# Four graph layers on 8 cores: every engine's order and every PSUM bank planned anew

## The chip, the cores and the metric

One Trainium2 chip, 8 cores, each with the same program on its own eighth of the batch (8 of 64 graphs). Nothing passes between the cores. The time is device microseconds of the slowest core. A core has TensorE (PE in the rows, its weight loads PEld), VectorE (DVE), ScalarE (ACT), GpSimd (POOL) and SyncE (SP), which here only issues transfers. Each runs its own queue in order and waits on semaphores.

## The reference

The input is x (64, 128, 256) and adj (64, 128, 128). Four residual layers follow each other, each on `h = relu(layernorm(x))`:

```python
# L0: weight = adj*exp(q k^T); x += (weight/rowsum) @ value
# L1: A*exp(leaky_relu(sj + si)), row-normalised; x += relu(sum_k T^k h Wk[k] + bk[k]), k = 0..2
# L2: softmax over axis 1 of leaky_relu(Wh1 + Wh2^T) where adj > 0.5; x += elu(att @ Wh)
# L3: w = softmax over nodes of sum((q k^T)/8 * adj); x += w * v
```

## The kernel before

Eight graphs of a core are worked as 4 pairs (`p` = 0..3, `j` = 0, 1 the graph in the pair). The four layers of a pair follow each other, and the pairs are staggered, so that while TensorE works on one pair the other engines prepare the next. Nodes lie on partitions; h has to be turned (`do_turn0` to `do_turn3`, transposes through `ident`) before it can be multiplied by weights. Most products are made in three parts, to keep precision: operands are split in an upper part (`_hi`, `_upper`, written by ACT) and a rest (`_lo`, `_rest`, written by DVE as a difference). So a product `do_X_hi` waits for ACT, and `do_X_lo` for DVE. The weights are split likewise by `do_upper_*` and `do_lower_*`; the key-query weights are first multiplied together on TensorE (`do_key_query_weights`).

All orders are written out by hand: every engine's block is a list of `do_...(p, j)` calls with `wait_ge` between them, and each PSUM tile has its bank from a table at the head. Nothing else sets the order. The first part of TensorE's list is 13 warm-up products (`do_warm_up(13)`, 128x512 on ones), then the key-query weights and 4 more single ones, then layer 0 of pairs 0 and 1. Two more single warm-up products stand between products of layer 0.

Names of the first stage: `do_stat0`, `do_aggr0` (DVE), `do_rstd0`, `do_norm0_1` (POOL), `do_norm0_0` (DVE) normalise; `do_turn0` turns; `do_hi0`, `do_h0` (ACT), `do_lo0` (DVE) take it from PSUM; `do_keyq_hi/lo` multiply by the key-query weights and `do_val0_hi/lo` by the value weights; `do_score0`, `do_exp0`, `do_att0` (POOL), `do_att0_up`, `do_att0_rest`, `do_mix0` are the attention; `do_xb` (POOL) adds the value bias to x; `do_attention1` and `do_attention2` are eight tiny passes each that make two columns of weights for layers 1 and 2 (they need `load_wt`). `do_lower_attention1` is DVE's difference of the first. `do_penalty` (DVE) makes the mask.

Names of the last stage: pair 3 is worked graph by graph (`...f` functions); `do_v_hi/lo` are its last value products; `do_sum3f` and `do_sum3` the softmax sums; `do_outv` (DVE) writes y for pairs 2 and 3, `do_out` (POOL) for pairs 0 and 1; `do_store` on SP issues eight stores of 128 KB.

The body of the engines' blocks calls the functions below.

## Time and profile before

| | us |
|---|---|
| median of 3 runs (lowest, highest) | 101.21 (100.36, 101.41) |
| the profiled execution, device time | 99.97 |
| its slowest core, span (core 3) | 98.2 |
| spans of all 8 cores | 96.0 to 98.2 |
| busy: PE, PEld, DVE, ACT, POOL | 91.3, 83.9, 66.1, 60.2, 48.4 |

The span runs from the first to the last instruction of a core; 1.8 us of the device time lie around the longest span. A row of a timeline gives start and duration of a group; matmuls overlap in the pipeline, so their cost is the distance of the starts, not the duration. The line numbers in rows are those of the kernel before; L68 is the line of the helper that issues all split products, and the tiles tell them apart: `h_hi,w_hi` with 256 columns is `do_keyq_hi`, `w_hi,h_hi` with 258 columns `do_val0_hi`, `do_hop2_hi` or `do_wh_hi`, with 512 `do_hop10_hi`, with 384 `do_vqk_hi`.

### The profile page before, as it was taken

How to read it: one execution, taken by the hardware profiler on the slowest of the kernel's cores; microseconds unless marked ns; L12 is line 12 of the kernel's file. 1: busy time of each engine (PE TensorE's matmuls, PEld its weight loads, DVE VectorE, ACT ScalarE, POOL GpSimd, SP SyncE). 2: the span in 40 equal slices, each digit the busy share in tenths (PEclk: the TensorE clock that was granted, in tenths of full speed). 3: DMA queues.
4: the chain of work that ended last, by engine and by line, in shares of the span. 5: the costliest groups of instructions: out<-in, count | busy, mean ns of one | idle time of the engine just before them, and what ended most of it. 6: DMA issues, size and time to landing. Idle time of an engine off the chain costs nothing.

```text
span 98.2 us, 1815 instructions; the slowest of 8 cores (96.0 to 98.2 us)
## 1 busy us (share of the span) xinstructions
PE 91.3 (93%) x605; PEld 83.9 (85%) x605; DVE 66.1 (67%) x239; ACT 60.2 (61%) x187; POOL 48.4 (49%) x92
## 2 busy tenths in 40 slices
PE   3999889999999999999999999999999999989930
PEld 3788779999999899898899998988899898978920
DVE  2323695587996783958565771295969698898960
ACT  5000623469992674745418968579999999855500
POOL 3164259738999956377653254202352742712400
PEclk9999975589999999999999999999999999999995
DMA  2979999820000000000000000000000000030044
GB/s 40 290 158 296 238 274 326 271 104 0 0 0 0 3 10 0 0 0 0 0 0 0 7 0 0 0 0 0 0 7 0 3 0 0 0 103 7 7 149 171
DMA packets 4294, 6.05 MB, mean 62 GB/s; under 512 B 438, under 2 KB 2748, under 8 KB 4284
## 3 DMA queue, kind: packets, MB, share of 16 engines
q1 hardware_dynamic: 4284, 5.92, 21.6%
q8 instruction: 5, 0.08, 0.4%
q14 instruction: 5, 0.04, 0.1%
HBM read 4.87 MB, written 1.05 MB: 60 GB/s over the span
## 4 chain that ended last, share of the span: by engine, by line
PE 58%; POOL 10%; DVE 9%; ACT 9%; DMA 7%; SPq 2%; issue 1%; ACTq 0%
PE psum L68 33%; DMA w_all<-weights_in 7%; PE psum L1097 6%; PE psum L1212 2%; PE psum L1151 2%; PE psum L1197 2%; POOL w_lo L494 2%; PE psum L1162 2%; DVE y L1827 2%; POOL att_rest L443 2%; DVE x L1794 2%; PE psum L1273 2%; PE psum L1228 2%; PE psum L1157 1%; POOL x L436 1%
## 5 line engine op out<-in xcount | busy, mean ns | idle before, releaser
L68 PE MATMUL psum<-w_hi,h_hi 128*128 128x258 f32 (+4 forms) x84 | 27.3, 339 | 0.1
L68 PE MATMUL psum<-w_lo,h_hi 128*128 128x258 f32 (+4 forms) x84 | 25.6, 318 | 0.0
L68 PE MATMUL psum<-w_hi,h_lo 128*128 128x258 f32 (+4 forms) x84 | 20.0, 325 | 0.0
L68 PEld LDWEIGHTS psum<-w_hi,h_hi 128*128 128x128 f32 x84 | 16.4, 196 | 1.1 <-DVE x L1790 0.2
L68 PEld LDWEIGHTS psum<-w_lo,h_hi 128*128 128x128 f32 x84 | 16.5, 196 | 0.5
L68 PEld LDWEIGHTS psum<-w_hi,h_lo 128*128 128x128 f32 x84 | 13.5, 197 | 0.3 <-DVE h_lo L1774 0.2
L1103 PE MATMUL psum<-ones_r 128*128 128x512 f32 x19 | 7.6, 557 | 1.6 <-DVE val_upper L1659 1.6
L1103 PEld LDWEIGHTS psum<-ones_r 128*128 128x128 f32 x19 | 5.3, 286 | 2.7 <-DVE val_upper L1659 1.6
L436 POOL TENSOR_TENSOR x<-x,value_bias 128x512 f32<-128x512 f32 x4 | 5.1, 1276 | 3.0 <-DVE value_bias L1694 2.2
L483 POOL TENSOR_SCALAR leaky<-leaky,suminv 128x128 f32<-128x128 f32 x8 | 2.9, 370 | 6.3 <-DVE suminv L1786 6.1
L654 ACT ACTIVATE w_hi<-w_all 128x514 fp32r<-128x514 f32 x1 | 0.6, 634 | 7.8 <-DMA w_all<-weights_in 7.8
L463 POOL TENSOR_SCALAR alpha<-alpha,rowinv 128x128 f32<-128x128 f32 x8 | 2.9, 369 | 4.6 <-DVE rowinv L1749 4.4
L439 POOL TENSOR_TENSOR att<-att,adjT 128x256 f32<-128x256 f32 x4 | 3.1, 781 | 3.8 <-ACT att L678 3.8
L1740 DVE TENSOR_TENSOR hop_rest<-psum,hop_upper 128x512 fp32r<-128x512 f32 x4 | 2.8, 690 | 3.3 <-ACT hop_cols L690 3.3
L1151 PE MATMUL psum<-h,keyq_sb 128*128 128x128 f32 x32 | 4.9, 291 | 0.0
L1761 DVE SCALAR_TENSOR_TENSOR x<-psum,x 128x256 f32<-128x256 f32 x8 | 3.4, 419 | 2.2 <-PE psum L1097 2.2
L479 POOL TENSOR_TENSOR rstd<-squares,minus_half 128x2 f32<-128x2 f32 x4 | 2.8, 696 | 4.2 <-ACT y L725 4.2
L1757 DVE TENSOR_TENSOR hop_rest<-psum,hop_upper 128x512 fp32r<-128x512 f32 x4 | 2.7, 687 | 3.0 <-ACT hop_upper L709 3.0
L1097 PE MATMUL psum<-hop_upper,transT_upper 128*128 128x256 f32 x16 | 4.8, 297 | 0.0
L68 PE MATMUL psum<-h_hi,w_hi 128*128 128x256 f32 x16 | 4.3, 300 | 0.5 <-DVE w_lo L1667 0.5
L1698 DVE BATCH_NORM_STATS2 stats<-x 128x6 f32<-128x256 f32 x8 | 3.0, 415 | 2.5 <-DMA x<-x_in 2.5
L471 POOL TENSOR_TENSOR rstd<-squares,minus_half 128x2 f32<-128x2 f32 x4 | 2.8, 701 | 3.6 <-ACT y L717 3.6
(187 smaller groups left out, 280.4 us busy)
## 6 DMA issues: line engine op xcount, KB each, us to landing
x<-x_in SPq DMA_DIRECT2D x4, 256.0 KB, 6.2
y_out<-y SPq DMA_DIRECT2D x8, 128.0 KB, 2.0
w_all<-weights_in SPq DMA_DIRECT2D x1, 770.0 KB, 9.5
w_all<-weights_in SPq DMA_DIRECT2D x1, 642.0 KB, 10.3
w_setup<-setup_in SPq DMA_DIRECT2D x2, 262.5 KB, 4.3
adjT<-adjT_in SPq DMA_DIRECT2D x4, 128.0 KB, 8.3
w_turned<-turned_in SPq DMA_DIRECT2D x2, 256.0 KB, 8.3
adj<-adj_in SPq DMA_DIRECT2D x4, 128.0 KB, 9.5
```

The source lines that it names most:

```text
L68: last = pe.matmul(out, a, b, start=(start and n == 0), stop=(stop and n == len(steps) - 1), skip_group_check=seeded)
L436: last = pool.tensor_tensor(x[:, p], x[:, p], value_bias[:, 0:1, :].broadcast_to([P, G, D]), ALU.add)
L439: last = pool.tensor_tensor(att0[:, p], att0[:, p], adjT[:, p], ALU.mult)
L463: last = pool.tensor_scalar(alpha[:, p, j], alpha[:, p, j], rowinv1[:, p, j:j + 1], 1.0, ALU.mult, ALU.mult)
L471: last = pool.tensor_tensor(rstd2[:, p], squares2[:, p], minus_half[:, :], ALU.pow)
L479: last = pool.tensor_tensor(rstd3[:, p], squares3[:, p], minus_half[:, :], ALU.pow)
L483: last = pool.tensor_scalar(att2[:, p, j], att2[:, p, j], suminv2[:, p, j:j + 1], 1.0, ALU.mult, ALU.mult)
L1097: last = pe.matmul(out, a[:, p, j], b[:, p, j], start=False, stop=(a is transT_rest), skip_group_check=True)
L1103: last = pe.matmul(warm[:, :], ones_r[:, :], ones_r[:, 0:1].broadcast_to([P, 2 * D]), start=True, stop=True)
L1151: last = pe.matmul(score0(p)[:, j], keyq_sb[:, p, c, N * j:N * (j + 1)], h0[:, p, c, N * j:N * (j + 1)], start=(c == 0), stop=(c == C - 1))
L1698: last = vec.bn_stats(stats0[:, p, j], x[:, p, j])
L1761: last = vec.scalar_tensor_tensor(x[:, p, j], hop10(p)[:, j, D:2 * D], 0.0, x[:, p, j], ALU.max, ALU.add, accum_out=total2[:, p, j:j + 1])
```

## The change

The work is the same but for two more warm-up products (8 single ones in place of 6). The order of nearly all calls on all five engines is new, and so are nearly all banks; the waits follow the new order (the semaphores `negmean0`, `val0_out`, `hop2_up` and `colrstd3f` are new, `hop_biases` is gone). Loads are issued in the same order; the stores are not.

```diff
-SMALL0_BANK = 5
-VBIAS_BANK = 4
+SMALL0_BANK = 3
+VBIAS_BANK = 3
...
-            pe.wait_ge(s_constants, 3)
+            pe.wait_ge(s_constants, 2)
             do_warm_up(13)
             pe.wait_ge(s_load_setup[0], 16)
             do_key_query_weights(0)
+            pe.wait_ge(s_pool_constants, 4)
             pe.wait_ge(s_load_setup[1], 16)
+            do_value_rows()
+            pe.wait_ge(s_norm0_0, 1)
+            do_turn0(0, 0)
+            pe.wait_ge(s_norm0_1, 1)
+            do_turn0(0, 1)
             do_key_query_weights(1)
...
+            do_score0(0, 0)
+            do_score0(0, 1)
+            pe.wait_ge(s_keyq_out, 2)
+            do_score0(1, 0)
+            do_score0(1, 1)
+            do_warm_up(1)
+            pe.wait_ge(s_load_wt[1], 16)
+            do_attention2()
+            pe.wait_ge(s_exp0, 4)
+            do_keyq_hi(2)
...
+            do_turn1(1, 1)
+            do_warm_up(1)
+            pe.wait_ge(s_x1, 8)
+            pe.wait_ge(s_norm1, 5)
+            do_turn1(2, 0)
+            do_warm_up(1)
...
             sync.wait_ge(s_out, 1)
+            do_store(0, 0)
             do_store(0, 1)
-            do_store(0, 0)
+            sync.wait_ge(s_out, 2)
+            do_store(1, 1)
+            do_store(1, 0)
             sync.wait_ge(s_outv, 1)
+            do_store(3, 0)
+            sync.wait_ge(s_outv, 2)
+            do_store(3, 1)
+            sync.wait_ge(s_outv, 3)
             do_store(2, 0)
+            sync.wait_ge(s_outv, 4)
             do_store(2, 1)
```

ACT at the start of the program, before: the first two rows are `do_upper_v0` (from the loaded weights `w_all`) and `do_upper_kq` (from PSUM), the third `do_hi0(0)`.

```order
L654 ACT_TABLE_LOAD
L654 ACTIVATE w_hi<-w_all 128x2x257
L650 ACTIVATE w_hi<-psum 128x2x257
L658 ACTIVATE h_hi<-psum 128x512
L662 ACTIVATE h0<-psum 128x512
L667 ACTIVATE keyq_sb<-psum,vectors 128x256 x2
L798 ACTIVATE w_hi<-psum 128x2x2
```

ACT at the same place, after:

```order
L665 ACT_TABLE_LOAD
L665 ACTIVATE h_hi<-psum 128x512
L657 ACTIVATE w_hi<-psum 128x2x257
L661 ACTIVATE w_hi<-w_all 128x2x257
L669 ACTIVATE h0<-psum 128x512
L665 ACTIVATE h_hi<-psum 128x512
L682 ACTIVATE val0_upper<-psum 128x2x256
```

`do_hi0(0)` and `do_upper_kq` now stand ahead of `do_upper_v0`, which waits for a load; `do_keyq_out(0)`, fourth to fifth before, is behind the split of the hop weights.

PE behind its first key-query product, before: `h_lo,w_hi` is `do_keyq_lo(0)`, the 128x8 row `do_bias_sums`, the 128x2 rows (four calls of two passes) `do_attention1`.

```order
L68 MATMUL psum<-h_lo,w_hi 128x256 x4
L1120 MATMUL psum<-w_setup,ones_r 128x8
L68 MATMUL psum<-w_hi,h_hi 128x258
L68 MATMUL psum<-w_lo,h_hi 128x258
L68 MATMUL psum<-w_hi,h_hi 128x258
L68 MATMUL psum<-w_lo,h_hi 128x258
L1273 MATMUL psum<-w_setup,w_turned 128x2 x4
L68 MATMUL psum<-w_hi,h_hi 128x258
L68 MATMUL psum<-w_lo,h_hi 128x258
L68 MATMUL psum<-w_hi,h_hi 128x258
L68 MATMUL psum<-w_lo,h_hi 128x258
L68 MATMUL psum<-w_hi,h_lo 128x258 x4
```

PE at the same place, after (it begins inside `do_keyq_hi(0)`):

```order
L68 MATMUL psum<-h_hi,w_lo 128x256
L68 MATMUL psum<-h_hi,w_hi 128x256
L68 MATMUL psum<-h_hi,w_lo 128x256
L68 MATMUL psum<-w_hi,h_hi 128x258
L68 MATMUL psum<-w_lo,h_hi 128x258
L68 MATMUL psum<-w_hi,h_hi 128x258
L68 MATMUL psum<-w_lo,h_hi 128x258
L68 MATMUL psum<-w_hi,h_lo 128x258 x2
L1140 MATMUL psum<-ident,normed 128x128 x4
L68 MATMUL psum<-w_hi,h_hi 128x258
```

The value products and the turning of pair 1 now come straight behind `do_keyq_hi(0)`; `do_keyq_lo(0)` and `do_attention1` come later, behind `do_keyq_hi(1)`.

DVE at the end of the program, before: `y<-` is `do_outv`, twice for pair 2, then once each for (3, 0) and (3, 1).

```order
L1842 TENSOR_REDUCE negmax3<-psum 128x1
L1827 SCALAR_TENSOR_TENSOR y<-psum,soft3,x 128x256 x2
L1850 TENSOR_TENSOR colrstd3<-expcol3,rstd3 128x1
L1853 RECIPROCAL suminv3<-psum 128x1
L1846 TENSOR_TENSOR shift3<-w3,negmax3 128x1
L1857 TENSOR_TENSOR soft3<-colrstd3,suminv3 128x1
L1850 TENSOR_TENSOR colrstd3<-expcol3,rstd3 128x1
L1827 SCALAR_TENSOR_TENSOR y<-psum,soft3,x 128x256
L1853 RECIPROCAL suminv3<-psum 128x1
L1857 TENSOR_TENSOR soft3<-colrstd3,suminv3 128x1
L1827 SCALAR_TENSOR_TENSOR y<-psum,soft3,x 128x256
```

DVE at the same place, after:

```order
L1879 TENSOR_TENSOR soft3<-colrstd3,suminv3 128x1
L1837 TENSOR_TENSOR colrstd3<-expcol3,rstd3 128x2
L1848 SCALAR_TENSOR_TENSOR y<-psum,soft3,x 128x256
L1840 RECIPROCAL suminv3<-psum 128x2
L1879 TENSOR_TENSOR soft3<-colrstd3,suminv3 128x1
L1844 TENSOR_TENSOR soft3<-colrstd3,suminv3 128x2
L1848 SCALAR_TENSOR_TENSOR y<-psum,soft3,x 128x256 x3
```

The last three rows of work are now `do_outv(3, 1)`, `do_outv(2, 0)` and `do_outv(2, 1)`, with nothing small between them.

## Rows read from the trace of the kernel before

**Rows 1.** The page, part 1: busy us (share), instructions.
```profile
PE 91.3 (93%) x605; PEld 83.9 (85%) x605; DVE 66.1 (67%) x239; ACT 60.2 (61%) x187; POOL 48.4 (49%) x92
```

**Rows 2.** All cores: span, mean granted clock.
```profile
core 2: 97.3 us, clock 0.996
...
core 3: 98.2 us, clock 0.951
...
core 5: 96.0 us, clock 0.994
```

**Rows 3.** Stretches of core 3: length, busy of PE, PEld, DVE, ACT, POOL, granted clock, DMA.
```profile
16.00:20.00 4.00, 4.00 (x19) 4.00 (x20) 1.61 (x9) 1.61 (x5) 3.21 (x7) 0.50 0.91 269
...
24.00:60.00 36.00, 35.94 (x270) 33.75 (x269) 25.41 (x74) 23.04 (x65) 23.50 (x43) 1.00 0.01 1
...
60.00:84.00 24.00, 23.93 (x162) 21.64 (x161) 17.25 (x76) 22.11 (x84) 9.16 (x20) 1.00 0.01 1
...
84.00:97.00 13.00, 9.78 (x69) 8.64 (x67) 10.38 (x47) 5.76 (x21) 3.43 (x4) 0.94 0.22 75
```

**Rows 4.** PE in order of time, core 3: start, us, group, idle before.
```profile
1.59 5.57 PE L1103 MATMUL psum<-ones_r 128*128 128x512 f32 x13 [1.59 <-DVE val_upper L1659]
...
10.27 0.95 PE L1115 MATMUL psum<-w_setup 128*128 128x1 f32 x8
...
11.69 0.39 PE L68 MATMUL psum<-h_hi,w_hi 128*128 128x256 f32 x1 [0.47 <-DVE w_lo L1667]
...
13.22 1.00 PE L68 MATMUL psum<-h_lo,w_hi 128*128 128x256 f32 x4 [0.32 <-DVE h_lo L1711]
...
17.88 1.06 PE L68 MATMUL psum<-w_hi,h_lo 128*128 128x258 f32 x4
```

**Rows 5.** PE in order of time, core 2.
```profile
22.74 0.71 PE L1151 MATMUL psum<-h,keyq_sb 128*128 128x128 f32 x4 [0.89 <-ACT keyq_sb L667]
...
23.90 0.39 PE L1157 MATMUL psum<-val_upper,att_upper 128*128 128x258 f32 x1 [0.44 <-POOL att_rest L443]
...
25.75 0.36 PE L68 MATMUL psum<-h_hi,w_hi 128*128 128x256 f32 x1
```

**Rows 6.** PE in order of time, core 5.
```profile
18.35 0.39 PE L68 MATMUL psum<-h_hi,w_hi 128*128 128x256 f32 x1 [0.75 <-ACT h_hi L658]
...
24.65 0.37 PE L68 MATMUL psum<-h_hi,w_hi 128*128 128x256 f32 x1
```

**Rows 7.** ACT in order of time, core 3.
```profile
9.79 0.63 ACT L654 ACTIVATE w_hi<-w_all 128x514 fp32r<-128x514 f32 x1 [7.79 <-DMA w_all<-weights_in]
...
10.33 0.58 ACT L650 ACTIVATE w_hi<-psum 128x514 fp32r<-128x514 f32 x1
...
14.69 0.84 ACT L667 ACTIVATE keyq_sb<-psum,vectors 128x256 f32<-128x256 f32 x2 [0.89 <-DVE vectors L1678]
```

**Rows 8.** DVE in order of time, core 3.
```profile
10.94 0.69 DVE L1667 TENSOR_TENSOR w_lo<-psum,w_hi 128x514 fp32r<-128x514 f32 x1
...
12.49 0.68 DVE L1711 SCALAR_TENSOR_TENSOR h_lo<-psum,h_hi 128x512 fp32r<-128x512 f32 x1
...
14.90 1.13 DVE L1877 CAST hop_bias<-hop_rows 32x256 fp32r<-32x256 f32 x1
```

**Rows 9.** The chain that ended last: start, us, what.
```profile
34.07 2.63 PE psum L68 x22
...
45.00 0.22 PE psum L1177 x2
```

**Rows 10.** DVE in order of time, core 3, the end.
```profile
85.01 1.52 DVE L1794 SCALAR_TENSOR_TENSOR x<-normed,x 128x256 f32<-128x256 f32 x1
...
92.28 0.87 DVE L1827 SCALAR_TENSOR_TENSOR y<-psum,soft,x 128x256 f32<-128x256 f32 x2
...
94.62 0.48 DVE L1827 SCALAR_TENSOR_TENSOR y<-psum,soft,x 128x256 f32<-128x256 f32 x1
```

**Rows 11.** POOL in order of time, core 3, the end.
```profile
84.97 1.29 POOL L487 TENSOR_TENSOR y<-y,x 128x512 f32<-128x512 f32 x1 [0.61 <-ACT y L766]
```

**Rows 12.** SP queue in order of time, core 3: the last stores.
```profile
95.44 0.94 SPq L358 DMA_DIRECT2D y_out<-y  x2
```

More of the change, by code:

```diff
@@ L556, in _ @@
             pool.wait_ge(s_rstd1, 1)
-            do_norm1(0, 0)
             do_norm1(0, 1)
@@ L560, in _ @@
             do_att0(2)
+            do_norm1(0, 0)
             pool.wait_ge(s_att0_up, 3)
             do_att0_rest(2)
+            pool.wait_ge(s_exp0, 8)
+            do_att0(3)
             pool.wait_ge(s_aggr1, 4)
@@ L831, in _ @@
             do_h0(1)
-            act.wait_ge(s_att0, 1)
-            do_att0_up(0)
+            act.wait_ge(s_keyq_lo, 1)
+            do_keyq_out(0)
             act.wait_ge(s_keyq_lo, 2)
@@ L871, in _ @@
             do_kbias(3)
-            act.wait_ge(s_keyq_lo, 4)
-            do_keyq_out(3)
+            act.wait_ge(s_turn1, 2)
+            do_hi1(0)
+            act.wait_ge(s_kbias, 4)
+            act.wait_ge(s_score0, 8)
+            do_exp0(3, 0)
+            do_exp0(3, 1)
+            act.wait_ge(s_att0, 4)
+            do_att0_up(3)
             act.wait_ge(s_hop2_lo, 2)
@@ L1346, in _ @@
             do_keyq_lo(2)
-            pe.wait_ge(s_exp0, 4)
-            do_keyq_hi(3)
-            pe.wait_ge(s_val0_rest, 2)
             do_val0_hi(2, 0)
+            pe.wait_ge(s_att0_rest, 1)
+            pe.wait_ge(s_weights_lower, 6)
+            do_mix0(0, 1)
+            do_val0_lo(2, 0)
+            do_mix0(0, 0)
+            pe.wait_ge(s_h0, 3)
+            do_turn0(3, 0)
+            do_turn0(3, 1)
             pe.wait_ge(s_keyq_out, 3)
@@ L1353, in _ @@
             do_score0(2, 1)
-            do_val0_lo(2, 0)
             do_val0_hi(2, 1)
-            pe.wait_ge(s_x1, 2)
+            pe.wait_ge(s_x1, 1)
+            pe.wait_ge(s_hi0, 4)
+            do_val0_hi(3, 1)
+            do_val0_lo(2, 1)
+            pe.wait_ge(s_lo0, 4)
+            do_val0_lo(3, 1)
+            do_keyq_hi(3)
+            do_keyq_lo(3)
             pe.wait_ge(s_att0_rest, 2)
+            pe.wait_ge(s_h0, 4)
+            do_mix0(1, 1)
+            pe.wait_ge(s_exp0, 6)
@@ L1374, in _ @@
-            do_keyq_lo(3)
-            pe.wait_ge(s_lo1, 1)
-            do_hop2_hi(0, 0)
-            do_hop2_lo(0, 0)
+            pe.wait_ge(s_keyq_out, 4)
+            do_score0(3, 0)
+            pe.wait_ge(s_norm1, 2)
+            pe.wait_ge(s_x1, 3)
+            do_turn1(0, 0)
+            do_turn1(0, 1)
+            do_score0(3, 1)
             pe.wait_ge(s_att0_rest, 3)
             do_mix0(2, 0)
+            do_mix0(2, 1)
+            pe.wait_ge(s_hi1, 1)
+            pe.wait_ge(s_val0_rest, 4)
@@ L1391, in _ @@
+            pe.wait_ge(s_x1, 6)
+            pe.wait_ge(s_att0_rest, 4)
+            do_mix0(3, 1)
+            do_mix0(3, 0)
+            pe.wait_ge(s_hop2_rest, 1)
             do_sjrow(0, 0)
             do_sjrow(0, 1)
-            do_score0(3, 1)
-            pe.wait_ge(s_hop2_rest, 1)
             do_hop10_hi(0, 0)
-            do_hop10_lo(0, 0)
-            pe.wait_ge(s_exp0, 8)
+            pe.wait_ge(s_norm1, 4)
+            pe.wait_ge(s_leaky1, 2)
+            do_turn1(1, 0)
+            do_turn1(1, 1)
@@ L1980, in _ @@
             do_stat1(0, 1)
-            vec.wait_ge(s_x1, 2)
-            do_stat1(0, 0)
+            vec.wait_ge(s_hi0, 4)
+            do_lo0(3)
             vec.wait_ge(s_stat1, 1)
             do_aggr1(0, 1)
+            do_stat1(0, 0)
             vec.wait_ge(s_stat1, 2)
             do_aggr1(0, 0)
+            vec.wait_ge(s_val0_out, 3)
+            do_val0_rest(2)
             vec.wait_ge(s_mix0, 4)
```

1166 lines of the change are left out of this document (562 added, 604 removed).

## The prediction

> **What bounds the kernel now.** I read the page's busy shares first: PE is busy 93% of the span, no other engine above 67% [rows 1]. The stretches then say where PE is the bound: from 24 to 84 us it is busy in all but 0.14 of 60 us [rows 3], and its starts lie at a fixed distance (22 products of 258 columns in 2.63 us are 0.12 us each; two turning passes in 0.22 us are 0.11 each [rows 9]). A busy PE need not be PE at its pace, so I also laid the distance of every two starts beside the usual one for that shape. From 24 to 60 us next to nothing is lost on any core, from 60 to 84 about 1 us, from 84 on another 1, and most of the waits stand before 24 us: on core 2 0.89 us for `do_keyq_out` and 0.44 for `do_att0_rest` [rows 5], on core 5 0.75 for `do_hi0` [rows 6], on core 3 0.47 for the key-query weights' rest and 0.32 for `do_lo0(0)` [rows 4]. A change of order cannot take away products. It can only close such waits, start earlier and end sooner behind the last product.
>
> The Trainium skill (Perfetto Trace Analysis, Identifying the Most-Contended Engine) would judge TensorE's headroom by the share of its weight loads and not by that of its products. Here that share is 85% [rows 1], which would leave 14.3 us of headroom against the waits of some 5 us that the distances of the starts show; I go by the latter, as the distances inside a run of products did not once fall below the usual ones.
>
> Core 3 is the slowest, 98.2 us against 97.3 on core 2 and 96.0 on core 5, and its mean granted clock is 0.951 against 0.996 and 0.994 [rows 2]. The cause stands in the stretch of 16 to 20 us: clock 0.50, the lower level of 1.2 GHz [rows 3], where products of 258 columns lie 0.21 us apart (four in the group of [rows 4]). Ahead of it PE had 0.9 us of one-column passes and the two waits of 0.47 and 0.32 [rows 4]. The lower level lasts from 14.3 to 20.7 us, 6.4 us, so 3.2 us of product time are lost, but the span only loses 0.9 against core 2, since the waits that core 2 has at 22 to 24 us [rows 5] are swallowed.
>
> **The start.** What stands ahead of the first key-query product is the same set: 13 warm-up products, eight passes for the key-query weights, turning of pair 0, value rows, 4 warm-up products, eight one-column passes. PE had done them at 11.0 us on core 3 and then waited for the weights' rest [rows 4]. On ACT the load's split (0.63 us, from the landing at 9.79) stood ahead of the split of the key-query weights [rows 7], and DVE followed at 10.94 [rows 8]. Now neither waits for the load: the key-query weights are complete near 9.1, ACT's 0.5 gives 9.65, DVE's 0.65 gives 10.3, before PE comes. PE itself starts up to 0.3 earlier, as it waits for two of the first memsets and not for three (it began at 1.59 [rows 4]). So the first product starts at 10.7, against 11.69 on core 3.
>
> **From there to pair 2's key-query products**, PE alone, with 0.12 per product and the waits where another queue is later: `do_keyq_hi(0)` to 11.7, six value products to 12.4; `do_norm0_0(1)` stands on DVE behind the statistics of pairs 2 and 3, for which the last x lands near 12, and I put it at 12.75, a wait of 0.35; turning, values, bias sums, `do_keyq_hi(1)` to 15.1, `do_attention1` (eight tiny passes, 0.9 as in [rows 4]) to 16.0, `do_keyq_lo(0)` and eight value products to 17.45. Then it waits for `do_lower_attention1`: DVE has `do_val0_rest(0)`, norm, penalty and the 1.13 us cast of the hop bias [rows 8] ahead of it and comes near 17.9, a wait of 0.45. `do_lo0(1)` (0.68 [rows 8]) behind it costs 0.4 more. 19.3 after the rests, 20.05 after a turning, a rest and a warm-up product; `do_keyq_out(0)` (0.84 [rows 7]) is there by 19.9, so nothing is waited for. Sixteen score passes of 0.11 and a warm-up product end at 22.1, `do_attention2` at 23.0, and `do_keyq_hi(2)` waits for pair 1's exponentials until 23.2. Waits in all: 1.4 us.
>
> Before, this same call (256 columns, `h_hi,w_hi`) started at 25.75 on core 2 and 24.65 on core 5 [rows 5, 6]. That is 2.55 and 1.45 us gained. By then the new order has done `do_attention2` (0.8) more, but not the six products of `do_mix0(0)` (0.72) and four turning passes of pair 3 (0.44): 0.35 back. Net 2.2 on core 2 and 1.1 on core 5. A walk leaves out some of the collisions between DVE and POOL, so for the core that ends last I take 1.9 and keep 1.1 to 2.4.
>
> **The middle.** Two warm-up products more stand at `do_turn1` of pairs 1 and 2: 2 x 0.23 = +0.47, as real products stand behind them; if PE would have waited for `do_norm1` there anyway they cost nothing. Turnings between products cost only their own 0.11, so their grouping is worth nothing. For the waits from 24 us on I have no reason on either side: on core 3 the distances of the starts show about 1.5 us of them up to 84 us before, and all of them hang on orders of ACT and DVE that are new. I take the same sum and keep a gain of 1.0 and a loss of 1.0 as bounds. Keeping DVE and POOL apart has one clear place: DVE's `do_x3` took 1.52 us, not 0.42, beside POOL's `do_out(0)` [rows 10, 11], and PE then waited about 0.45; it is inside that bound.
>
> **The end.** Before, the last product was a softmax sum, then reciprocal, `do_soft3f` and `do_outv(3, 1)` (0.48, from 94.62 to 95.10 [rows 10]). SP was behind by then: pair 1's two stores stood between, the last two issues run from 95.44 to 96.38 [rows 12], and the span ended at 98.2, 3.1 us behind the last y. Now pair 1's stores come first, and three `do_outv` (0.4 each by [rows 10]) follow the last value product. From the last product's end: 1.3 for the three y, 2.5 from the last y (3.1 less the backlog of 0.8, plus 0.2 for issues of 0.47 against y's every 0.4), 3.8 in all against 4.15 before. I take -0.3, with 0 and -0.6 as bounds.
>
> **The sum.** For core 2, which shows what core 3 would be without the lower clock: 97.3 - 1.9 + 0.47 + 0 - 0.3 = 95.6. The profiled execution took 99.97 with a longest span of 98.2, so 1.8 lie around it: 97.4, that is 2.6 below its own time. That execution lies under all three timed ones (100.36 to 101.41), which likely had more of such low stretches; I carry the difference to the median: 101.21 - 2.6 = 98.6. Were the timed ones freed of theirs altogether, it would be 97.4 less the gain bounds.
>
> **The rivals.** (a) The forecast, no core with a low stretch that matters: 98.6, 0.50. (b) **The lower clock stays on some core.** For it: PE still has 0.9 us of one-column passes just ahead of the first product and tiny passes at 15 and 22. Against it: between 10.7 and 15 us there are 0.35 us of waits where there were 0.8. Its price was 0.9 (core 3 against core 2): 99.5, 0.22. The Trainium skill (TensorE: Matmul & The Clock Gate, Part 1: The HAM clock gate) calls the lower rate the default, which activity lifts; core 3 agrees as far as it fell behind idle and tiny passes. (c) **New waits in layers 2 and 3 give the gain back.** ACT is busy 22.1 of the 24 us from 60 to 84 [rows 3]; if PE comes 1.9 us earlier and ACT's order there is not earlier with it, PE waits for ACT, up to 1.9 us: 100.5 to 101. 0.18, and this is also what it would look like if the two engines were kept apart only on paper. (d) **Slower: the lower level falls in the dense part.** Two waits in a row now stand at 17.5 and 18.2 us, behind tiny passes. If PE falls there, what follows up to 24 us has hardly a wait to swallow it, so each us at 1.2 GHz costs 0.5. It decides from 7 us on: then 3.5 are lost where 2.6 were won, and 8 us give 98.6 + 4.0 = 102.6. 0.10.
>
> **How the numbers follow.** The likeliest is (a), 98.6. Its own bounds: head +0.8 and -0.5, middle 1.0 either way, end 0.3 either way, which hardly fall together: 97.0 to 100.1. (b) and (c) lie within 101.4, (d) is left out, as is the best corner. Range 96.9 to 101.4. A measurement of this kernel can tell about 1% from no change, 1.0 us. Faster by over 1% (under 100.2) are (a) and (b): 0.72; the same (c): 0.18; slower over 102.2 is (d): 0.10.
>
> **What would show it.** First key-query product at 10.7 with no wait ahead of it; pair 2's (the third run of `h_hi,w_hi` with 256 columns) at 23.0 to 23.8; waits on `do_lower_attention1` and `do_lo0(1)` near 17.5 and 18.2; clock 1.00 in every stretch from 8 to 88 us on all cores; PE busy in full from 24 to 84; no `do_x3` above 0.5 us; the last product some 3.8 us before the span's end. I am wrong if pair 2 starts as late as 24.6, if a stretch at 0.50 remains, or if PE's starts between 44 and 84 lie further apart than before.

## The result: 96.5 us, faster than forecast

| | before | changed | difference |
|---|---|---|---|
| median (lowest, highest), 4 runs each | 100.78 (100.05, 101.41) | 96.52 (96.28, 96.70) | ratio 0.958, 95% [0.950, 0.966] |
| profiled execution, device time | 99.97 | 96.44 | -3.5 |
| longest span | 98.2 (core 3) | 94.7 (core 0) | -3.5 |
| span of core 2 | 97.3 | 94.4 | -2.9 |

Forecast were 98.6 and a range of 96.9 to 101.4: the direction was right, the gain was 4.3 us against 2.6, and the time lies 0.4 below the range. In the sets with the experiments the kernel before had medians of 99.1 to 99.8, the changed one 96.60 and 96.55; why the former moves so much is a finding of its own, below. In some executions one core or more runs longer than the rest, mostly with a stretch at the lower clock; medians take in all executions, and the ratios leave out those that are clearly longer for it.

The page of the changed kernel, part 1, beside [rows 1]: the same work and the two warm-up products in a shorter span.

```profile
PE 88.6 (94%) x607; PEld 80.9 (85%) x607; DVE 65.3 (69%) x239; ACT 60.1 (63%) x187; POOL 50.3 (53%) x92
```

Spans and mean granted clocks, beside [rows 2]. The core that stood out, core 3 at 0.951, is one of eight now.

```profile
core 0: 94.7 us, clock 0.990
...
core 2: 94.4 us, clock 0.989
core 3: 94.5 us, clock 0.990
```

Stretches of core 3, beside [rows 3]. From 16 to 20 us the granted clock is 1.00 where it was 0.50, and PE issues 35 matmuls there instead of 19. From 60 to 84 PE is a little less busy than before (23.68 against 23.93).

```profile
16.00:20.00 4.00, 4.00 (x35) 3.98 (x35) 4.00 (x10) 3.33 (x9) 3.77 (x6) 1.00 0.88 274
...
60.00:84.00 24.00, 23.68 (x158) 21.32 (x157) 19.80 (x82) 21.90 (x84) 10.73 (x20) 1.00 0.00 1
```

PE in order of time on core 3, beside [rows 4]. The warm-up starts 0.17 earlier, the first key-query product at 11.26 instead of 11.69 with no wait ahead of it, and pair 2's at 22.12.

```profile
1.42 5.92 PE L1113 MATMUL psum<-ones_r 128*128 128x512 f32 x13 [1.42 <-DVE val_upper L1680]
...
10.45 0.95 PE L1125 MATMUL psum<-w_setup 128*128 128x1 f32 x8
11.26 0.36 PE L68 MATMUL psum<-h_hi,w_hi 128*128 128x256 f32 x1
...
22.12 0.36 PE L68 MATMUL psum<-h_hi,w_hi 128*128 128x256 f32 x1
```

ACT on core 3, beside [rows 7]: the load's split (second row) is behind that of the key-query weights, as the change wrote it. The first row also shows that the weights' upper part starts at 9.77, not 9.1.

```profile
9.77 0.60 ACT L657 ACTIVATE w_hi<-psum 128x514 fp32r<-128x514 f32 x1 [0.27 <-PE psum L1118]
10.27 0.63 ACT L661 ACTIVATE w_hi<-w_all 128x514 fp32r<-128x514 f32 x1
```

DVE on core 2, beside the cast in [rows 8]. The same cast of the hop bias, 1.13 us before, takes 0.28; the attention weights' rest stands at 16.83 and the rest of pair 1's h at 16.90, where the forecast had 17.9 for the first. The two engines are not kept apart everywhere: the other cast of the same shape (first row) now stands beside GpSimd's `do_xb(1)` and takes 0.86, 0.54 before, but PE has no wait behind it.

```profile
13.35 0.86 DVE L1902 CAST hop_rows_hi<-hop_rows 32x256 fp32r<-32x256 f32 x1
...
16.63 0.28 DVE L1899 CAST hop_bias<-hop_rows 32x256 fp32r<-32x256 f32 x1
16.83 0.14 DVE L1891 TENSOR_TENSOR w_lo<-psum,w_hi 128x4 fp32r<-128x4 f32 x1
16.90 0.67 DVE L1732 SCALAR_TENSOR_TENSOR h_lo<-psum,h_hi 128x512 fp32r<-128x512 f32 x1
17.50 1.13 DVE L1727 TENSOR_SCALAR normed<-x,moments,rstd 128x256 f32<-128x256 f32 x1
```

**Where the time came from.** I laid the distances of PE's starts beside the usual ones per shape, as for the prediction, and summed what lies above, on core 2 (before, after, in us): 10 to 14 us 1.05 and 0.02; 14 to 24 us 2.21 and 0.49; 24 to 36 us 0.73 and 0.29; 36 to 60 us 0.20 and 0.60; 60 to 84 us 1.02 and 1.38; behind it 1.52 and 1.17. Together 6.73 against 3.95, that is 2.8 less. Two things stand outside these sums and cancel: by 8 us PE was 0.5 ahead (its row began 0.17 earlier, and its pace went over from 0.43 to 0.21 us a product at 7.0 us and not at 7.7), and the two added products take 0.47. So the last product starts 2.83 earlier (93.12 to 90.29). So on a core without the lower clock the change is worth its closed waits, and nearly all of them stand before 24 us: pair 2's key-query products start at 22.02 instead of 25.75 (22.0 in the mean of all cores after, 25.2 in that of all but core 3 before). Of the 3.7 us, 0.35 is work that now comes later, as forecast.

### The profile page after: what moved, and what is told of

Its sections match the earlier page's. It is cut to its first block, busy times and chain, and to the rows that moved or that the text cites. A ratio compares the mean times of both kernels' runs of the same rounds, so it can differ in the third digit from the quotient of the medians.

```text
span 94.7 us, 1835 instructions; the slowest of 8 cores (94.0 to 94.7 us)
## 1 busy us (share of the span) xinstructions
PE 88.6 (94%) x607; PEld 80.9 (85%) x607; DVE 65.3 (69%) x239; ACT 60.1 (63%) x187; POOL 50.3 (53%) x92
## 3 DMA queue, kind: packets, MB, share of 16 engines
q1 hardware_dynamic: 4284, 5.92, 21.8%
HBM read 4.87 MB, written 1.05 MB: 63 GB/s over the span
## 4 chain that ended last, share of the span: by engine, by line
PE 79%; POOL 7%; DVE 5%; ACT 4%; issue 2%; DVEq 0%
PE psum L68 41%; PE psum L1113 8%; PE psum L1107 5%; PE psum L1161 3%; PE psum L1222 3%; PE psum L1140 2%; PE psum L1118 2%; PE psum L1207 2%; PE psum L1172 2%; PE psum L1167 2%; POOL normed L462 2%; POOL rstd L458 2%; PE psum L1227 1%; PE psum L1187 1%; POOL normed L479 1%
## 5 line engine op out<-in xcount | busy, mean ns | idle before, releaser
L68 PE MATMUL psum<-w_lo,h_hi 128*128 128x258 f32 (+4 forms) x84 | 24.7, 311 | 0.0
L68 PEld LDWEIGHTS psum<-w_hi,h_lo 128*128 128x128 f32 x84 | 12.6, 189 | 0.1
L1113 PE MATMUL psum<-ones_r 128*128 128x512 f32 x21 | 8.9, 565 | 1.4 <-DVE val_upper L1680 1.4
L665 ACT ACTIVATE h_hi<-psum 128x512 fp32r<-128x512 f32 x4 | 2.4, 595 | 9.7 <-PE psum L1140 9.7
L1778 DVE TENSOR_TENSOR hop_rest<-psum,hop_upper 128x512 fp32r<-128x512 f32 x4 | 2.8, 690 | 3.2 <-ACT hop_upper L718 3.1
L471 POOL TENSOR_SCALAR normed<-x,negtotal 128x256 f32<-128x256 f32 x4 | 1.9, 480 | 5.4 <-ACT negtotal L722 5.4
L462 POOL TENSOR_SCALAR normed<-x,negmean,rstd 128x256 f32<-128x256 f32 x8 | 4.6, 571 | 0.2
L1107 PE MATMUL psum<-hop_upper,transT_rest 128*128 128x256 f32 x16 | 4.5, 282 | 0.0
L1107 PE MATMUL psum<-hop_rest,transT_upper 128*128 128x256 f32 x16 | 4.5, 281 | 0.0
L1765 DVE CUSTOM_DVE_ANT_0 alpha<-leaky,adj 128x128 f32<-128x128 f32 x8 | 2.1, 288 | 3.5 <-ACT leaky L710 3.5
```

Of the source, the lines that this page charges most:

```text
L68: last = pe.matmul(out, a, b, start=(start and n == 0), stop=(stop and n == len(steps) - 1), skip_group_check=seeded)
L462: last = pool.tensor_scalar(normed[:, p, j, 0:D], x[:, p, j], negmean1[:, p, j:j + 1], rstd1[:, p, j:j + 1], ALU.add, ALU.mult)
L1107: last = pe.matmul(out, a[:, p, j], b[:, p, j], start=False, stop=(a is transT_rest), skip_group_check=True)
L1113: last = pe.matmul(warm[:, :], ones_r[:, :], ones_r[:, 0:1].broadcast_to([P, 2 * D]), start=True, stop=True)
```

## The experiments

Sixteen runs were made, in four sets: the changed kernel, e3, e4, e5; then e1, e2, e7, e9; then the changed kernel, e6, e8, e10; then e11 to e14. All ratios are to the kernel before in the same set. So where a run of the second or fourth set is held against the changed kernel, the two are of different sets.

| kernel | median us | ratio, 95% |
|---|---|---|
| changed kernel, first set | 96.60 | 0.973 [0.964, 0.981] |
| changed kernel, third set | 96.55 | 0.976 [0.974, 0.979] |
| before, kq split first | 99.33 | 1.001 [0.998, 1.005] |
| before, waits filled | 98.48 | 0.992 [0.988, 0.995] |
| changed, load's split first | 98.72 | 0.993 [0.987, 0.998] |
| changed, four warm-ups less | 97.13 | 0.979 [0.974, 0.984] |
| changed, two mid warm-ups less | 96.79 | 0.974 [0.963, 0.985] |
| changed, stores of pair 1 late | 97.63 | 0.983 [0.975, 0.992] |
| before, stores of pair 1 first | 99.62 | 1.003 [0.999, 1.007] |
| changed, no value-bias sums | 96.47 | 0.973 [0.969, 0.977] |
| before, no value-bias sums | 97.54 | 0.984 [0.978, 0.989] |
| changed, cast x4 | 98.94 | 0.998 [0.994, 1.002] |
| changed, cast x4, no sums | 97.37 | 0.981 [0.976, 0.985] |
| changed, cast x4, sums in halves | 97.79 | 0.986 [0.981, 0.991] |
| changed, out(1) in halves | 96.25 | 0.974 [0.970, 0.977] |
| changed, all sums in halves | 97.14 | 0.979 [0.974, 0.983] |

The changed kernel itself, in two sets:

> The changed kernel again, as the yardstick of this set. It should repeat 96.3 to 96.7 us. Theory A (the head's order took the waits away): pair 2's key-query products start near 22.0 us on every core, and no core shows a stretch at a granted clock of 0.50 between 8 and 88 us. Theory B (the runs before were only unlucky): some execution here would be 1 us longer with a low stretch.

> The changed kernel again, beside the three below, which are measured against it. Between 96.3 and 96.9 as before.

### Which part of the gain is the clock

**e1: the kernel before with ACT's split of the key-query weights ahead of the load's.**

```diff
-            act.wait_ge(s_load_w0, 16)
-            do_upper_v0()
             act.wait_ge(s_key_query_weights, 2)
             do_upper_kq()
             act.wait_ge(s_turn0, 2)
             do_hi0(0)
+            act.wait_ge(s_load_w0, 16)
+            do_upper_v0()
...
+            vec.wait_ge(s_weights_upper, 1)
+            do_lower_kq()
             vec.wait_ge(s_weights_upper, 2)
-            do_lower_kq()
```

> The kernel before with one thing changed: ScalarE splits the key-query weights and takes pair 0 ahead of the loaded value weights, and VectorE's split of them waits for the first alone. Theory A (the early start is worth its length): the first key-query product starts 0.4 to 0.9 us earlier on the cores that waited. But the waits at 18 and 22 to 24 us hang on other queues, so only 0 to 0.5 us arrives: 100.3 to 100.8. Rival (the low clock of some core is brought on by the wait at 11 us): it is gone in all executions, and the time falls to 99.2 to 99.6.

The same as before in time, 99.33. On core 3 the first key-query product starts at 10.85 with no wait, but PE then waits 0.81 instead of 0.32 for `do_lo0(0)`: the one wait became the other. All the same, of its 10 executions not one had its slowest core below a clock of 0.98.

**e2: the kernel before with four warm-up products in its first two waits.**

```diff
+            do_warm_quiet()
+            do_warm_quiet()
             pe.wait_ge(s_weights_lower, 1)
             pe.wait_ge(s_hi0, 1)
             do_keyq_hi(0)
+            do_warm_quiet()
+            do_warm_quiet()
             pe.wait_ge(s_lo0, 1)
```

> The kernel before with four more warm-up products laid into its two first waits: two ahead of the first key-query product, two ahead of its rest product. They add up to 0.9 us of PE work, of which some 0.8 lies in waits. Theory: the low granted clock follows the idle and tiny passes of 10 to 13 us; then no core shows it, and the time is 99.2 to 99.8 though work was added. Rival: the timed runs of before are slow for another reason; then 100.8 to 101.3.

0.8% below the kernel before, 98.48, though it has 0.9 us of products more and no order of the work is changed. The slowest core had a clock of 0.988 or more in all ten executions. But the clock is not the whole of it. Against the executions of the kernel before whose slowest core also kept 0.98 (98.95, below), 0.5 us is still gained, and the profiles show it at the other end of the kernel. SP on core 2, the last six issues before and then in e2:

```profile
92.03 3.40 SPq L358 DMA_DIRECT2D y_out<-y  x6
```
```profile
92.04 2.78 SPq L358 DMA_DIRECT2D y_out<-y  x6
```

In the kernel before the issue of `do_store(2, 1)` takes 1.05 us on core 2 and 0.86 to 1.28 on all eight cores, where the other stores' take 0.33 to 0.46 on most, and the issue for the last y starts 0.63 behind that y. In e2 it takes 0.41 to 0.48 on six cores, and from the last product's start to the end of the span it is 3.50 to 3.58 us there, against 3.95 and 4.03 on the other two (0.79 and 0.97) and 3.93 to 4.49 in the kernel before. Why that one issue is long stays open; in the changed kernel no store's takes over 0.46.

**e4: the changed kernel with the load's split first again.**

```diff
+            act.wait_ge(s_load_w0, 16)
+            do_upper_v0()
             act.wait_ge(s_turn0, 2)
             do_hi0(0)
             act.wait_ge(s_key_query_weights, 2)
             do_upper_kq()
-            act.wait_ge(s_load_w0, 16)
-            do_upper_v0()
...
-            vec.wait_ge(s_weights_upper, 1)
+            vec.wait_ge(s_weights_upper, 2)
             do_lower_kq()
-            vec.wait_ge(s_weights_upper, 2)
             do_lower_v0()
```

> The changed kernel with one thing put back: ScalarE splits the loaded value weights first (it waits for their load), then takes the turned pair 0 and the key-query weights; VectorE's split of the latter waits for both. Theory A, that PE has no wait left between its first product and pair 2 and so a late start goes to the end in full: first key-query product 0.8 to 1.3 us later (near 12.0 to 12.4) and the time 97.3 to 97.8. Rival, slack further on (0.4 us of waits near 38.8) takes part of it up: under 97.1. If PE's wait there brings the low clock, over 98.5.

This brings the lower clock back, in each of its 10 executions. PE in order of time on core 0, and the stretch of 14 to 16 us there (granted clock 0.50, the lower level of 1.2 GHz; 12 matmuls in 2 us):

```profile
9.89 0.95 PE L1125 MATMUL psum<-w_setup 128*128 128x1 f32 x8
12.38 0.39 PE L68 MATMUL psum<-h_hi,w_hi 128*128 128x256 f32 x1 [1.53 <-DVE w_lo L1688]
...
13.83 0.42 PE L68 MATMUL psum<-w_hi,h_hi 128*128 128x258 f32 x1
```
```profile
14.00:16.00 2.00, 2.00 (x12) 2.00 (x11) 1.96 (x7) 0.00 (x0) 1.62 (x4) 0.50 1.04 332
```

Ahead of the fall PE had eight one-column passes and a wait of 1.53. Core 6 of the same execution had a wait of 0.52 there and stayed at 1.00: its span is 94.6, that of core 0 97.0. The length of the wait does not decide it, though. Cores 2 and 3 of the same execution, in this order: core 2 waited longer and had no low stretch, core 3 fell.

```profile
12.12 0.38 PE L68 MATMUL psum<-h_hi,w_hi 128*128 128x256 f32 x1 [1.58 <-DVE w_lo L1688]
```
```profile
11.68 0.38 PE L68 MATMUL psum<-h_hi,w_hi 128*128 128x256 f32 x1 [1.02 <-DVE w_lo L1688]
```

```profile
core 0: 97.0 us, clock 0.971
...
core 2: 95.5 us, clock 0.988
core 3: 96.3 us, clock 0.973
...
core 6: 94.6 us, clock 1.000
```

In the kernel before it was the same passes, then 0.47 and 0.32 on core 3 [rows 4], but cores 0, 1 and 7 had 0.49 to 0.66 and then 0.32 or 0.33 in the same execution and did not fall.

**e9: the changed kernel without its four single warm-ups ahead of the one-column passes.**

```diff
             do_key_query_weights(1)
-            do_warm_up(1)
-            do_warm_up(1)
-            do_warm_up(1)
-            do_warm_up(1)
             pe.wait_ge(s_biases, 1)
```

> The changed kernel without the four single warm-up products ahead of the eight one-column passes (the waits that count products follow). PE then comes 0.9 us earlier to the passes and waits for the key-query weights' rest at 10.9. If the head is free of the low clock because PE's queue is full there: some cores show 0.50 in a stretch and the time is 97.4 to 98.5. If the four only fill: start and time as with them, 96.3 to 96.6. If PE was late for the weights: up to 0.4 us faster on the slowest core.

0.5 slower than with them, 97.13. Two of its four executions (97.45 and 97.11) had their slowest core at 0.973 and 0.971, as the fallen cores of e4 had. No trace of these two was kept, and in the profiled one, 96.79, no core fell although each had a wait of about 0.6 ahead of its first key-query product. So e9 points to the four as what keeps the clock up, but does not show it. They hold the first product up by 0.1 at most (10.8 in the mean of the eight cores without them, 10.9 with).

**What the executions say together.** In the four sets with the experiments the kernel before ran 66 times. In 40 executions the slowest core had a mean clock of 0.98 or more: 98.52 to 99.70, median 98.95. In 26 it was below: 99.48 to 101.75, median 100.2. The changed kernel ran 14 times, the result's four included, and no core of any was below 0.98. So 98.95 - 96.55 = 2.4 us is gained without the lower clock, and what the lower clock adds depends on how many cores and executions fall: 1.8 us in the set by which the result stands (100.78), 0.2 to 0.8 in the later ones.

### The head: a cast and a GpSimd sum

**e8: the changed kernel with three casts more on VectorE**, so that the step costs what the prediction put there.

```diff
             def do_hop_bias_upper():
+                vec.tensor_copy(hop_rows_hi[0:32, :], hop_rows[0:32, :])
+                vec.tensor_copy(hop_rows_hi[64:96, :], hop_rows[0:32, :])
+                vec.tensor_copy(hop_rows_hi[96:128, :], hop_rows[0:32, :])
                 last = vec.tensor_copy(hop_bias[0:32, :], hop_rows[0:32, :])
```

> The changed kernel with three more casts of the hop-bias rows (32x256, into rows that nobody reads) ahead of the one on VectorE, so that the step costs 4 x 0.28 = 1.12 us, which is what the prediction put there (1.13). Theory: the forecast of pair 2's start failed mainly on this term: do_lower_attention1 then comes at 17.7 instead of 16.85, TensorE waits near 17.6 for it or for do_lo0(1), and pair 2's key-query products start at 22.6 to 23.0 instead of 22.0; the delay has hardly a wait to fall into and reaches the end in large part: 97.1 to 97.5. Rival: the delay is swallowed by waits further on (VectorE has room at 20 us): pair 2 later by under 0.3, time 96.5 to 96.8; then the short cast does not explain the forecast's miss.

98.94, far more than expected. Five of its twelve executions had their slowest core below a clock of 0.98; the other seven have a median of 98.3, which is still 1.8 above the changed kernel. DVE and then POOL on core 2 show it: three casts at 0.28 or 0.29, and the fourth, with the same shape and types, at 1.25, since it begins just behind the start of GpSimd's `do_xb(2)` and ends just behind its end (17.84 + 1.25 = 19.09 against 17.55 + 1.41 = 18.96).

```profile
16.95 0.28 DVE L1899 CAST hop_rows_hi<-hop_rows 32x256 fp32r<-32x256 f32 x1
17.24 0.29 DVE L1900 CAST hop_rows_hi<-hop_rows 32x256 fp32r<-32x256 f32 x1
17.54 0.29 DVE L1901 CAST hop_rows_hi<-hop_rows 32x256 fp32r<-32x256 f32 x1
17.84 1.25 DVE L1902 CAST hop_bias<-hop_rows 32x256 fp32r<-32x256 f32 x1
...
17.55 1.41 POOL L440 TENSOR_TENSOR x<-x,value_bias 128x512 f32<-128x512 f32 x1
```

PE on the same core waits in full, and pair 2 starts at 24.14:

```profile
19.23 0.44 PE L1140 MATMUL psum<-ident,normed 128*128 128x128 f32 x2 [1.24 <-DVE w_lo L1891]
...
24.14 0.36 PE L68 MATMUL psum<-h_hi,w_hi 128*128 128x256 f32 x1
```

The step costs 2.1 us and not 1.12, so it is not the test that was planned. What it shows is that VectorE's delay goes on to PE in full: the step has grown by 1.83 us, and on core 2 the distance from the first key-query product to pair 2's by 1.80 (from 10.95 to 12.75). It also shows what a wait does there: on core 6, behind a wait of 1.43, the granted clock was 0.50 from 21.3 to 24.7 us, and the core's span is 98.3 against 95.7 to 96.6 on the others.

**e11 and e7: the changed kernel with and without the three casts, and no value-bias sums on GpSimd**, so layer 0's value bias is missing in the result.

```diff
-            do_xb(0)
...
-            do_xb(1)
...
-            do_xb(2)
...
-            do_xb(3)
```

> The changed kernel with GpSimd's four additions of the value bias to x left out, so its result lacks that bias. They are the two-input GpSimd operations beside which VectorE's took long. What collisions and GpSimd's queue still cost up to 26 us is thereby gone: VectorE's cast of the hop bias rows (0.86 us) and norms (1.13) should fall to 0.3 and 0.4. If PE is bound by its products in the head the time stays at 96.5 within 0.2; if it hangs on these queues it falls to 95.5 to 96.1.

> The changed kernel with the three casts more, and without GpSimd's four value-bias sums (do_xb; the bias of layer 0's values is left out of the result). In the kernel with casts alone three took 0.28 us and the fourth 1.25, as it had slipped beside do_xb(2); here all four should take 0.28 to 0.29, 1.15 in all, the number that the prediction had. It is set beside the changed kernel without the sums, 96.5. Theory (the head has next to no wait left to swallow a delay of VectorE): TensorE waits 0.3 to 0.6 us near 17.5, pair 2's products start 0.4 to 0.7 later than 21.5, the time is 96.9 to 97.2. Rival 1: a delay of VectorE without the collision is swallowed: 96.5. Rival 2: what cost 2.4 us was something else in the casts (an access to the same rows): 98 and more.

96.47 without and 97.37 with the casts: three more of 0.29 cost 0.9, so a delay of VectorE reaches the end in full. (The profiled execution of e11 took 300 us, so its trace isn't read.) And e7 beside the changed kernel says that the collisions which are left in it, such as the normalisation of 1.13 us at 17.50 above (0.40 in e7), cost nothing in the end.

**e12: the kernel before without the value-bias sums**, the same edit.

> The kernel before without GpSimd's four value-bias sums (that bias is left out of the result): no VectorE instruction of layer 0 can be held by them. Theory of the change's words (collisions of VectorE and GpSimd cost the kernel before time): the cast falls from 1.13-1.25 us to 0.28, do_keyq_out and what follows come earlier, 0.5 to 1.5 us go: 97.6 to 98.6. Rival (the order as such sets the waits of the kernel before, do_keyq_out stands behind other splits on ScalarE, and VectorE had room): 98.8 to 99.2, the same.

97.54, which is 1.7 us faster, where e7 was worth 0.1. So the kernel before did pay for the four sums. DVE of the kernel before and of e12 on core 2, the same instructions:

```profile
15.04 1.25 DVE L1877 CAST hop_bias<-hop_rows 32x256 fp32r<-32x256 f32 x1
...
19.31 1.60 DVE L1861 TENSOR_TENSOR w_lo<-w_all,w_hi 128x512 fp32r<-128x512 f32 x1
20.83 1.76 DVE L1865 TENSOR_TENSOR w_lo<-w_all,w_hi 128x1024 fp32r<-128x1024 f32 x1
```
```profile
13.89 0.27 DVE L1873 CAST hop_bias<-hop_rows 32x256 fp32r<-32x256 f32 x1
...
18.82 1.23 DVE L1857 TENSOR_TENSOR w_lo<-w_all,w_hi 128x512 fp32r<-128x512 f32 x1
19.97 1.21 DVE L1861 TENSOR_TENSOR w_lo<-w_all,w_hi 128x1024 fp32r<-128x1024 f32 x1
```

And PE's wait of 0.89 for `do_keyq_out` [rows 5] hung on GpSimd as well: in the kernel before, ACT's queue stood at `do_att0_up` until POOL had its `do_att0` done, which took 1.19 us, and `do_keyq_out` was behind it.

```profile
20.32 1.19 POOL L439 TENSOR_TENSOR att<-att,adjT 128x256 f32<-128x256 f32 x1
...
21.54 0.42 ACT L682 ACTIVATE att_upper<-att 128x256 fp32r<-128x256 f32 x1 [1.25 <-POOL att L439]
21.87 0.82 ACT L667 ACTIVATE keyq_sb<-psum,vectors 128x256 f32<-128x256 f32 x2
```

How much of the 1.7 is held instructions and how much is GpSimd's shorter queue, e12 can't part, as it takes away both. The changed kernel gets below e12 with all four sums in it, by 1.0.

**e13 and e14: GpSimd's sums in halves**, with and without the casts.

```diff
             def do_xb(p):
-                last = pool.tensor_tensor(x[:, p], x[:, p], value_bias[:, 0:1, :].broadcast_to([P, G, D]), ALU.add)
+                for j in range(G):
+                    last = pool.tensor_tensor(x[:, p, j], x[:, p, j], value_bias[:, 0, :], ALU.add)
```

> The changed kernel with the three casts more, and GpSimd's value-bias sums each cut into two instructions of 256 columns. Theory (VectorE is held for the rest of one GpSimd instruction, and let in at its end): the fourth cast takes 0.6 to 0.7 us and not 1.25, pair 2's products start 0.5 us earlier than 24.1, the time lies 0.4 to 0.7 below 98.9, and the kernel without sums is lower still. Rival: GpSimd's next instruction goes first again, the cast takes 1.25 still: 98.4 to 98.9.

> The changed kernel with do_out(1) and all four value-bias sums of GpSimd in halves, as a version to keep. Theory: the first is worth 0.3 as measured, and the others nothing, since the kernel without them altogether took 96.5 like the changed one: 96.2, the same as with do_out(1) alone. Rival: a held normalisation of pair 2 or 3 (1.13 us at 17.5) does cost on some cores: 95.9 to 96.0.

With the casts, halves help: 97.79 against 98.94 (98.3 without the executions at the lower clock), all four casts at 0.48 or less and pair 2 at 22.3 to 23.4. In e13 the casts ended ahead of the third pair's sum, so the seam itself isn't shown by it. Without them they hurt: 97.14 against 96.25 with only `do_out(1)` cut. POOL and PE on core 2 show how: the normalisation on POOL is now the one that is held, 1.64 us (0.84 in the changed kernel), as it ran beside DVE's 1.21 us difference of the hop weights (second block), everything behind it on POOL is later, and PE waits 1.20 us for the attention's rest.

```profile
19.41 1.64 POOL L435 TENSOR_SCALAR normed<-x,negmean,rstd 128x256 f32<-128x256 f32 x1
...
25.19 0.39 PE L1172 MATMUL psum<-val_upper,att_upper 128*128 128x258 f32 x1 [1.20 <-POOL att_rest L448]
```
```profile
19.49 1.21 DVE L1892 TENSOR_TENSOR w_lo<-w_all,w_hi 128x1024 fp32r<-128x1024 f32 x1
```

### Middle and end

**e3: the changed kernel without the two single warm-ups at `do_turn1`.**

```diff
             do_turn1(1, 1)
-            do_warm_up(1)
             pe.wait_ge(s_x1, 8)
             pe.wait_ge(s_norm1, 5)
             do_turn1(2, 0)
-            do_warm_up(1)
```

> The changed kernel without the two single warm-up products at the turning of pairs 1 and 2 in layer 1. My prediction priced them at 0.47 us, so the time would fall to 96.05. The rival from the trace after, which shows PE 0.40 and 0.19 us late beside those two products: they lie in a wait for GpSimd's norms, and the time stays at 96.5 within 0.2.

96.79: nothing is won. PE around them in the changed kernel on core 2:

```profile
38.34 0.46 PE L1113 MATMUL psum<-ones_r 128*128 128x512 f32 x1
38.98 0.41 PE L1172 MATMUL psum<-ident,normed 128*128 128x128 f32 x2 [0.19 <-POOL normed L462]
39.15 0.46 PE L1113 MATMUL psum<-ones_r 128*128 128x512 f32 x1
39.57 0.44 PE L1172 MATMUL psum<-ident,normed 128*128 128x128 f32 x2
```

PE waits for POOL's normalisation of pair 2 behind each of them. Without them the waits from 36 to 48 us are 1.02 to 1.07 on cores 0 and 3, with them 0.61 to 0.69: the products stand in time that is lost anyway.

**e5: the changed kernel with pair 1's stores behind pair 3's, and e10: the kernel before with them ahead of pair 2's.** The edit of e5:

```diff
-            sync.wait_ge(s_out, 2)
-            do_store(1, 1)
-            do_store(1, 0)
             sync.wait_ge(s_outv, 1)
             do_store(3, 0)
             sync.wait_ge(s_outv, 2)
             do_store(3, 1)
+            sync.wait_ge(s_out, 2)
+            do_store(1, 1)
+            do_store(1, 0)
```

> The changed kernel with the two stores of pair 1 issued behind those of graph pair 3, as they stood near the end before. The prediction gave the earlier stores 0.3 us (the last issues stood in a backlog): 96.8. If the queue has no backlog worth it: 96.5 within 0.15. If each of the two issues of 0.47 us counts in full: 97.4.

> The kernel before with pair 1's two stores ahead of pair 2's and nothing else. Theory: the order of stores in itself is worth nothing there, since do_out(1) ends at 92.5 on core 2, so six issues of 0.49 from there end at 95.5, as now (95.4): the same, within 0.2 of the kernel before. Rival (the prediction's reading of the backlog): with pair 1 out of the way the last two y are stored as they come, and 0.4 to 0.6 us go.

In the changed kernel their place is worth 1.0 us: both issues at their full price, about 0.45 to 0.49 each, ahead of the last two. In the kernel before it is worth nothing, as expected, for there `do_out(1)` ended at 92.5 and now at 88.6. SP on core 2, changed kernel: two issues at 88.63, done before the first y, then four to 92.42, 1.9 ahead of the span's end.

```profile
88.63 0.81 SPq L361 DMA_DIRECT2D y_out<-y  x2
...
90.33 2.09 SPq L361 DMA_DIRECT2D y_out<-y  x4
```

**e6: the changed kernel with `do_out(1)` in halves.**

```diff
             pool.wait_ge(s_scaled3, 4)
-            do_out(1)
+            do_out_half(1, 0)
+            do_out_half(1, 1).then_inc(s_out, 1)
```

> The changed kernel with GpSimd's last output sum of pair 1 (do_out(1), 1.09 us over 512 columns) cut into two instructions of 256 columns. In the changed kernel VectorE's do_shift3f(3, 0) took 0.70 us beside it instead of 0.16, and TensorE waited 0.60 us for the exponential behind it. Theory (VectorE is held for the rest of the one GpSimd instruction): the shift is let in at the seam some 0.5 us earlier, the last products start 0.3 to 0.5 earlier, the time falls to 96.1 to 96.3. Rival 1: the hold is not bound to the instruction's end, or GpSimd's second half goes first: no change, 96.6. Rival 2: the end is bound by the six stores in a row on SyncE (0.45 to 0.49 us each) which begin with out(1): then an earlier y saves nothing either, 96.5 to 96.7.

As expected, 96.25, with executions from 95.92 to 96.67; the changed kernel beside it had 96.51 to 96.64 and one of 98.67. It is the fastest version, though the two intervals overlap a little. DVE and POOL of the changed kernel on core 2, and then of e6: the two shifts take 0.85 beside the whole sum and 0.40 beside the halves, so DVE is let in at the seam; PE's wait of 0.45 behind the first is gone.

```profile
87.84 0.85 DVE L1867 TENSOR_TENSOR shift<-w,negmax 128x1 f32<-128x1 f32 x2
...
87.51 1.09 POOL L491 TENSOR_TENSOR y<-y,x 128x512 f32<-128x512 f32 x1 [2.02 <-ACT y L775]
...
88.91 0.61 PE L1277 MATMUL psum<-expcol,ones_r 128*128 128x1 f32 x4 [0.45 <-ACT expcol L787]
```
```profile
87.52 0.40 DVE L1871 TENSOR_TENSOR shift<-w,negmax 128x1 f32<-128x1 f32 x2
...
87.19 1.23 POOL L495 TENSOR_TENSOR y<-y,x 128x256 f32<-128x256 f32 x2 [2.02 <-ACT y L779]
...
88.13 0.61 PE L1281 MATMUL psum<-expcol,ones_r 128*128 128x1 f32 x4
```

## Why the prediction missed

**The bound was read rightly.** PE's waits before 24 us were what the order could close, and on core 2 the closed waits (2.8 us) are the gain. The headroom by the share of weight loads, 14.3 us, was no guide: that share is 85% before and after.

**The start was forecast too early.** Forecast 10.7, measured 11.07 on core 2 and 11.26 on core 3, so 0.9 and 0.4 were gained and not 1.0. The key-query weights were complete 0.6 later than I put them, but that is not what held the start: on core 3 their rest was there at 11.10 us and PE came at 11.26, without a wait. PE's own row was longer. Its 13 warm-up products took 5.92 us against 5.57 in [rows 4], as all of them lay 0.43 us apart, while before the pace went over to 0.21 at 6.8 us. So PE was 0.13 later behind them, and I had it up to 0.3 earlier.

**The failed step is the head's term: 1.9 forecast, 3.4 measured** (core 2: 25.75 - 22.02 less the 0.35 of work; the bound was 2.4, and in the mean of the cores it is 2.8). From the first key-query product to pair 2's the walk had 12.5 us, and it took 10.95 on core 2 (10.87 to 11.58 over the cores): 1.55 too long, of which the later start takes 0.37 back. And I had taken another 0.3 off the walk's own 2.2, for collisions that it left out; together these make the miss of 1.5.

Of the 1.55, 0.85 are the two waits for `do_lower_attention1` and `do_lo0(1)`, which stood behind the cast of the hop bias. I took the cast at 1.13 us from [rows 8], and it took 0.28. That row was not the price of the instruction but of its place: beside a GpSimd sum. The change moved it to a place without one, and I carried the collision along. That such a delay would have reached PE and the end in full is shown by e8 (1.83 us more of casts, 1.80 more from the first product to pair 2) and by e11 beside e7 (0.87 us more, 0.90 in time). The other waits (0.35 for `do_norm0_0(1)`, 0.2 for the exponentials) did not come either: DVE had the normalisation from 12.30 on, 0.45 earlier than I put it, and PE went to its turning at 12.84 without a gap. VectorE beside GpSimd I looked for only at `do_x3` [rows 10, 11]; it mattered more in the head (e12).

**The middle came out near its number, but for another reason, which is luck in part.** From pair 2's start to the last product 0.55 was lost on core 2 (3.38 to 2.83), and I had +0.47 for two warm-up products. e3 shows that they are free: without them PE waits instead for POOL's normalisation at 38.7 us. By the sums above, the waits changed by -0.44 from 24 to 36 us, +0.40 up to 60, +0.36 up to 84 and -0.35 behind it, next to nothing together. `do_x3` stays below 0.5 us as forecast.

**The end: -0.3 forecast, -0.1 measured** (from the start of the last product to the end of the span, 4.15 to 4.07 on core 2). The 3.8 from the last product's end came out, 1.3 up to the last y and 2.5 behind it. What failed is the number beside it: 4.15 counts from the start of the old last product, and from its end it was 3.9. Nor did I see the long issue of a store in the old end, about 0.6 us (under e2). The change got rid of it and lost nearly as much by having three y behind the last product.

**The carry to the median was the second error.** For core 2 the sum gives 97.3 - 2.9 = 94.4 with the measured terms and 95.6 with mine: 1.2 us of miss. Another 1.2 (98.6 - 97.4) is that I took the gain off the median of 101.21, in which the lower clock was contained, and kept the freed case (97.4) as an aside; 0.3 goes back, as the slowest core was 94.7. My own forecast (a) said that no core would have a low stretch that matters, so the sum should have started from a time without one. The range's low end, 96.9, left that freed case only the head's bound (97.4 - 0.5); with the bounds of the middle and the end it would have been 95.6.

**The rivals.** (b), the lower clock, did not come in 14 executions. e4 shows that the order of the splits on ACT keeps it away, and e9 points to the four single warm-up products, which the kernel before had too, but ahead of the turning and not right ahead of the one-column passes. That a core falls behind passes and waits, which I took over from core 3, is not a rule: cores with longer waits did not. (c) blamed ACT in layers 2 and 3. From 60 to 84 us 0.36 was lost, but the two waits over 0.1 us there on core 2 are for POOL's normalisation and for DVE's x, so ACT is not shown as the cause. (d) did not come, as the waits that it needed were not there; where e8 put one, core 6 did fall in the dense part and lost about 2 us.

## What to carry to other kernels

The duration of an instruction in a trace belongs to its place: before it is carried to a new order, look for what ran beside it on GpSimd and find a row of the same shape that stood alone. If some executions contain a slower clock, start the sum from one that doesn't when the forecast says that it goes away. A single warm-up product in a wait that stands anyway costs nothing (e3), and in the first microseconds four of them kept the lower clock away in ten executions out of ten (e2). When a run gains without a reason at the place of its edit, look at the other end of the trace before the gain is put down to the edit.
